# Two expert mixtures that weigh the inner units by router weights, with stationary second weights and one bank per group

## The edit

The router weights of a group are transposed on PE (WT0, WT1), copied by ACT to SBUF, stored to a scratch in memory, and read back spread over the partitions: each chunk gets a tile [128, 512] that holds on each partition the weight of that inner unit's expert for each token. POOL multiplies the silu output by it (in the second mixture: the hidden units of the second layer). Then the second-layer weights [128, 64] of a chunk are the stationary operand, the weighted hidden units [128, 512] the moving one. All 11 chunks of a group add up in one bank, even chunks in output partitions 0 to 63 and odd ones in 64 to 127, issued in pairs. ACT copies the bank to SBUF (MC), four products with `fold` (two identity matrices on top of each other) bring it back to tokens on the partitions and add the halves (MF), and DVE adds the residual. The second mixture does the same with three products per group (L3, LC, LF), and its bias is a product of the bias table with the transposed router weights. The u3 product of a chunk now comes two steps after its u1 product, and the second layer three or four steps after. The slots of all steps have new values.

```diff
-LAG0 = 2
+MIXES = NG * NCH
+LAG_U3, LAG_W2 = 2, 4
+NHID, NWB, NGATE = 6, 8, 3
...
         elif step == "M0":
-            if g < NG * NCH:
-                uses += [(("u1", g), 2 * (g % 2), 1), (("u3", g), 2 * (g % 2) + 1, 0)]
-            uses += [(("pair", q, j), 4 + j % 2, 1) for q, j, n, first, last in parts_after(g - LAG0) if first]
+            if g < MIXES:
+                uses.append((("u1", g), 2 * g % 3, 1))
+            if 0 <= g - LAG_U3 < MIXES:
+                uses.append((("u3", g - LAG_U3), (2 * g + 1) % 3, 0))
+            uses += [(("acc", c // NCH), 4, 1) for c in second_after(g) if c % NCH == 0]
...
-SPACING = {"first1": 8.5, "first2": 17, "first3": 25.5, "second1": 10.8, "second2": 21.6, "second3": 32.4,
-           "third1": 6.9, "third2": 13.8, "third3": 20.3,
-           "head": 2.2, "pair": 2.3, "chunk": 1, "piece": 0.9, "mix": 67.6}
+SPACING = {
+    "first1": 8.5, "first2": 17.17, "first3": 25.73, "second1": 10.61, "second2": 21.65, "second3": 32.33,
+    "third0": 0.73, "third1": 7.07, "third2": 19.91, "third3": 26, "head": 2.26, "pair": 1.95, "chunk": 1,
+    "piece": 0.96, "mix": 71.09,
+}
...
+        def second_read(eng, c):
+
+            if c % NCH == NCH - 1:
+                wait_full(eng, ("acc", c // NCH))
+            else:
+                eng.wait_ge(s.w2_ok, second_done(c))
...
+            def load_weights(c):
+
+                if c < NWB:
+                    if c < 4:
+                        wait_full(sp, ("s", 2, NH - 1))
+                    else:
+                        sp.wait_ge(s.qkpad_ok, NG)
+                else:
+                    sp.wait_ge(s.gw_ok, c - NWB + 1)
+                q = c // NCH
+                for e, lo, hi in loads_of(c):
+                    part = scratch[0, e, 512 * q:512 * q + 512]
+                    sp.dma_start(wb[c % NWB][lo:hi], part.partition_broadcast(hi - lo)).then_inc(wb_in[c % NWB], 16)
...
+                elif step == "L2":
+                    g, c = g
+
+                    if c == 0:
+                        sp.wait_ge(weights_out1[g], 16)
+                    if g:
+                        sp.wait_ge(s.hw_ok, 3 * (g - 1) + c + 1)
...
+                    for k in range(2):
+                        part = scratch[1, 2 * c + k, 512 * g:512 * g + 512]
+                        sp.dma_start(wb1[c][C * k:C * k + C], part.partition_broadcast(C)).then_inc(wb1_in[c], 16)
...
 POOL
-                    for q, j, n, first, last in parts_after(g - LAG0 - 1):
-                        if last and j:
-
-                            wait_read(pool, ("pair", q, j))
-                            if j > 1:
-                                pool.wait_ge(s.acc0_ok, 3 * q + j - 1)
-                            pool.tensor_tensor(acc[q], weighted[0] if j == 1 else acc[q], weighted[j],
-                                               ALU.add).then_inc(s.acc0_ok, 1)
+                    if g < MIXES:
+
+                        wait_read(pool, ("u1", g))
+                        pool.wait_ge(wb_in[g % NWB], landed(g))
+                        pool.tensor_tensor(gate[g % NGATE], gate[g % NGATE], wb[g % NWB], ALU.mult).then_inc(s.gw_ok, 1)
...
+                elif step == "L3":
 
                     g, c = g
...
+                    t = 3 * g + c
+                    wait_read(pool, ("h2c", g, c))
+                    pool.wait_ge(wb1_in[c], 32 * (g + 1))
+                    pool.tensor_tensor(hid2[t % 2], hid2[t % 2], wb1[c], ALU.mult).then_inc(s.hw_ok, 1)
...
 ACT
+                elif step == "MC":
+                    wait_full(act, ("acc", g))
+                    if g:
+
+                        wait_full(act, ("tok", g - 1))
+                    read(copy(acc_s, at(("acc", g))[:]), ("acc", g))
...
 DVE
-                read(tt(weighted[j], at(("pair", q, j))[:].rearrange("p (t e c) -> p t e c", t=GT, e=2),
-                        bc(grp(rs[0].w, q)[:, :, 2 * j:2 * j + 2], C), ALU.mult), ("pair", q, j))
-
-            def finish(q):
-
-                dve.wait_ge(s.acc0_ok, 3 * (q + 1))
-                tt(folded[q], acc[q][:, :, 0], acc[q][:, :, 1], ALU.add).then_inc(s.fold0_ok, 1)
-                dve.wait_ge(s.fold0_ok, q + 1)
-                dve.wait_ge(s.h12_ok, q + 1)
-                tt(grp(h2, q), folded[q], grp(h12, q), ALU.add).then_inc(s.h2_ok, 1)
...
+                    c = g - LAG_U3
+                    if 0 <= c < MIXES:
+                        if c >= NHID:
+
+                            second_read(dve, c - NHID)
+                        wait_full(dve, ("u3", c))
+                        dve.wait_ge(s.gw_ok, c + 1)
+
+                        tt(hid[c % NHID], at(("u3", c))[:], gate[c % NGATE], ALU.mult).then_inc(s.hid_ok, 1)
+                elif step == "MF":
+                    wait_full(dve, ("tok", g))
+                    dve.wait_ge(s.h12_ok, g + 1)
+                    tk = at(("tok", g))[:, 0:GT * C].rearrange("p (t c) -> p t c", t=GT)
+                    read(tt(grp(h2, g), tk, grp(h12, g), ALU.add), ("tok", g))
...
 PE
-                for i in range(GT):
-                    lo = 2 * C * i + C * (es[0] - 2 * j)
-                    ins = mm(at(key)[:, lo:lo + C * len(es)], hid[n][:, P * i:P * i + P],
-                             w2_sb[:, off + C * es[0]:off + C * (es[-1] + 1)], start=(first and i == 0))
...
+            def second(c):
+
+                q, n = divmod(c, NCH)
+                half = C * (n % 2)
+                if n == 0:
+                    wait_free(pe, ("acc", q))
+                ins = mm(at(("acc", q))[half:half + C, :], w2_sb[:, n], hid[c % NHID], start=(n < 2))
...
+                    for u, c, off in (("u1", g, 0), ("u3", g - LAG_U3, NCH * P)):
+                        if 0 <= c < MIXES:
+                            q, n = divmod(c, NCH)
+                            wait_free(pe, (u, c))
+                            if u == "u1" and c >= 2 + LAG_U3:
+
+                                pe.wait_ge(s.hid_ok, c - 1 - LAG_U3)
...
+                    pair = second_after(g)
+                    if pair:
+                        pe.wait_ge(s.hid_ok, pair[-1] + 1)
+                    for c in pair:
+                        second(c)
+                elif step in ("WT0", "WT1"):
...
+                    for i in range(GT):
+                        ins = pe.transpose(at(key)[0:e, P * i:P * i + P], rs[lay].w[:, GT * g + i], ident[:])
+                    written(ins, key)
+                elif step == "MF":
+                    wait_read(pe, ("acc", g))
+                    wait_free(pe, ("tok", g))
+                    for i in range(GT):
+                        ins = mm(at(("tok", g))[:, C * i:C * i + C], acc_s[:, P * i:P * i + P], fold[:], start=(i == 0))
+                    written(ins, ("tok", g))
...
                 elif step == "L3":
...
-                    mm(at(key)[:], ones33[:], bc_mid(b3_hl[:, P * c:P * c + P], GT))
-                    for i in range(GT):
-                        ins = mm(at(key)[:, P * i:P * i + P], hid2[(3 * g[0] + c) % 2][:, P * i:P * i + P],
-                                 mixp("ew3")[:, P * c:P * c + P], start=False)
...
+                        mm(at(key)[C:P, :], b3_sb[:], weights_T1[g % 2][:])
+                    pe.wait_ge(s.hw_ok, t + 1)
+                    half = C * (c % 2)
+                    ins = mm(at(key)[half:half + C, :], w3s[:, c, 0], hid2[t % 2], start=(c == 0))
```

More of the change, by code:

```diff
@@ L159, in bank_plan, with second_after @@
     return bank, full, free, done
-def parts_after(t):
-    if not 0 <= t < NG * NCH:
+def second_after(t):
+    c = t - LAG_W2
+    if not 0 <= c < MIXES or c % NCH % 2:
         return []
-    q, n = divmod(t, NCH)
-    return [(q, j, c, c == PAIR_CHUNKS[j][0], c == PAIR_CHUNKS[j][-1]) for j, c in PART_AFTER[n]]
-FIRST = {
[L175 to L180, removed]
+    return [c] if c % NCH == NCH - 1 else [c, c + 1]
@@ new lines, in second_done, with loads_of, landed @@
+def second_done(c):
+    return c - c // NCH + 1
+def loads_of(c):
+    kind, m = CHUNKS[c % NCH]
+    if kind == "f":
+        return [(m, 0, P)]
+    es = range(3 * m, min(3 * m + 3, NE0))
+    return [(e, REM * i, P if e == es[-1] else REM * i + REM) for i, e in enumerate(es)]
+def landed(c):
+    return 16 * sum(len(loads_of(k)) for k in range(c % NWB, c + 1, NWB))
+FIRST = {
+    "F0a": -8.74, "F0b": -8.08, "F0c": 6.68, "F0e": 7.85, "F0d": 10.73, "F1a": 12.32, "F1b": 17.23, "S": 19.46,
+    "N": 21.17, "T": 23.35, "V": 24.81, "F3a": 31.36, "F3b": 33.01, "F3c": 34.55, "F4a": 35.7, "F4e": 40.27,
+    "F4b": 45.6, "R0": 47.25, "WT0": 50.3,
@@ L198, in steps_in_order @@
+SPACING = {
[3 more added lines that the diff above has]
+}
 def steps_in_order():
-    steps = [(SPACING["mix"] + SPACING["chunk"] * t, "M0", t) for t in range(NG * NCH + LAG0 + 1)]
+    mix, chunk = SPACING["mix"], SPACING["chunk"]
+    steps = [(mix + chunk * t, "M0", t) for t in range(MIXES + LAG_W2)]
@@ L201, in steps_in_order @@
     for g in range(NG):
+        last = NCH * g + NCH - 1 + LAG_W2
```

(145 more changed lines are left out.)

142 lines of the change are left out of this document (71 added, 71 removed), and 3 rows, old and new, of the table SECOND.

## The computation

```python
# layer 0
flat = _rmsnorm(x, ln2_w).reshape(-1, Cx)
probs = jax.nn.softmax(flat @ router_w.T, axis=-1)
tp, ti = jax.lax.top_k(probs, TOPK)                      # TOPK = 2
tp = tp / (jnp.sum(tp, axis=-1, keepdims=True) + 1e-09)
weights = jnp.sum(tp[..., None] * jax.nn.one_hot(ti, NE, dtype=flat.dtype), axis=1)
for e in range(NE):                                      # NE = 8
    hh = jax.nn.silu(flat @ w1[e].T) * (flat @ w3[e].T)
    out = out + weights[:, e:e + 1] * (hh @ w2[e].T)
# layer 1
rh = jax.nn.relu(features @ router_w1 + router_b1)
expert_logits = jax.nn.softmax(rh @ router_w2 + router_b2, axis=-1)
top_w, top_i = jax.lax.top_k(expert_logits, TOP_K)       # TOP_K = 2 of E = 6
routing_weights = jax.nn.softmax(top_w, axis=-1)
h1 = jax.nn.relu(jnp.einsum('bsd,edh->bseh', features, expert_w1) + expert_b1)
h2 = jax.nn.relu(jnp.einsum('bseh,ehf->bsef', h1, expert_w2) + expert_b2)
expert_out = jnp.einsum('bsef,efo->bseo', h2, expert_w3) + expert_b3
sel = jnp.take_along_axis(expert_out, top_i[:, :, :, None], axis=2)
combined = jnp.sum(sel * routing_weights[..., None], axis=2)
```

## Where the time went without the edit

| | before |
|---|---|
| median of 3 runs | 341.37 us |
| lowest to highest | 339.23 to 345.14 us |
| span of the profiled execution | 335.3 us |
| PE busy (matmuls) | 252.3 us, 75% |
| PEld busy (weight loads) | 202.9 us, 61% |
| DVE busy | 182.7 us, 54% |
| ACT busy | 137.7 us, 41% |
| POOL busy | 100.3 us, 30% |
| DMA | 4.78 MB |

### One profiled run, no edit

How to read it: one execution, slowest core, us unless ns; L and a number is a source line. 1 busy time by engine, 2 the same in 40 slices (tenths; PEclk the granted TensorE clock), 3 DMA queues, 4 the chain that set the end, 5 groups by cost and what they waited for, 6 DMA issues and landing times.

```text
span 335.3 us, 4584 instructions
## 1 busy us (share of the span) xinstructions
PE 252.3 (75%) x1588; PEld 202.9 (61%) x1596; DVE 182.7 (54%) x444; ACT 137.7 (41%) x370; POOL 100.3 (30%) x141
## 2 busy tenths in 40 slices
PE   1264278355788888965999999989997955997982
PEld 1143146145677777854999987977887742564541
DVE  4955991543444443472486543744465574265875
ACT  1206340235868686634453246343533423333210
POOL 8515010573436262411003131311133122031333
PEclk9999995756999999995999999979999955999998
DMA  6600000000000000000000000000000000000001
GB/s 192 281 0 1 2 0 0 0 2 2 0 2 0 0 4 0 2 0 0 2 0 2 0 4 0 2 0 0 2 0 2 0 1 0 2 1 0 16 18 31
DMA packets 3683, 4.78 MB, mean 14 GB/s; under 512 B 2491, under 2 KB 2765, under 8 KB 3533
## 3 DMA queue, kind: packets, MB, share of 16 engines
q1 hardware_dynamic: 3264, 3.67, 3.4%
q10 hardware_dynamic: 301, 0.81, 0.7%
q0 software_dynamic: 96, 0.01, 0.1%
HBM read 3.97 MB, written 0.52 MB: 13 GB/s over the span
## 4 chain that ended last, share of the span: by engine, by line
PE 51%; DVE 25%; ACT 8%; POOL 7%; issue 6%; DMA 1%; POOLq 0%; DVEq 0%; ACTq 0%
PE bank L1240 44%; POOL ninv L579 3%; PE bank L1356 2%; DVE mcol L865 2%; PE bank L1417 2%; ACT later L797 1%; DMA mcol_i<-mask_col 1%; DVE ynorm L1011 1%; DVE arena L881 1%; DVE smax L1143 1%; PE bank L1396 1%; DVE xhl L1017 1%; DVE later L1086 1%; DVE arena L1177 1%; DVE w_l L962 1%
## 5 line engine op out<-in xcount | busy, mean ns | idle before, releaser
L1240 PEld LDWEIGHTS bank<-w_sb,arena 128*128 128x128 f32 x416 | 53.6, 193 | 3.8
L1177 DVE TENSOR_TENSOR arena<-bank,later 128x512 f32<-128x512 f32 x44 | 30.2, 691 | 42.9 <-ACT later L797 37.1
L1240 PE MATMUL bank<-w_sb,arena 128*128 128x64 f32 (+1 forms) x416 | 52.0, 272 | 0.0
L1240 PE MATMUL bank<-xT,w_h 128*128 128x512 f32 x88 | 40.0, 454 | 1.2 <-ACT xT L646 0.8
L797 ACT ACTIVATE later<-bank 128x512 f32<-128x512 f32 x44 | 26.0, 596 | 35.5 <-PE bank L1240 35.3
L1240 PE MATMUL bank<-xT,w_l 128*128 128x512 f32 x88 | 36.1, 410 | 0.0
L763 ACT ACTIVATE arena<-bank,smax_n 128x128 f32<-128x128 f32 x64 | 22.6, 367 | 18.4 <-DVE smax_n L1145 18.4
L1356 PE MATMUL bank<-ident,xhl 128*128 128x128 f32 x48 | 10.0, 346 | 22.7 <-DVE xhl L1017 22.7
L611 POOL TENSOR_TENSOR arena<-arena,sinv 128x512 f32<-128x512 f32 x16 | 16.9, 1057 | 27.9 <-DVE sinv L1150 27.9
L571 POOL TENSOR_SCALAR nve<-nss 128x4 f32<-128x4 f32 x16 | 3.5, 220 | 66.6 <-DVE nss L1006 66.2
L1143 DVE TENSOR_REDUCE smax<-bank 128x4 f32<-128x512 f32 x16 | 11.1, 691 | 21.0 <-PE bank L1240 21.0
(11 more groups left out here) (288 smaller groups left out, 545.2 us busy)
## 6 DMA issues: line engine op xcount, KB each, us to landing
later<-w SPq DMA_DIRECT2D x1, 1408.0 KB, 10.0
arena<-x_row SPq DMA_DIRECT2D x4, 256.0 KB, 6.9
mix_w<-mixw ACTq DMA_DIRECT2D x1, 598.5 KB, 7.4
w_sb<-w SPq DMA_DIRECT2D x1, 512.0 KB, 10.5
out<-h SPq DMA_DIRECT2D x4, 128.0 KB, 2.0
ffn_w<-ffnw SPq DMA_DIRECT2D x1, 117.0 KB, 7.3
att_w<-attw ACTq DMA_DIRECT2D x1, 112.8 KB, 5.7
tok_w<-tokw ACTq DMA_DIRECT2D x1, 82.5 KB
```

What stands on the lines that cost most here:

```text
L1177: tt(hid[n], at(("u3", g))[:], gate[g % 3], ALU.mult).then_inc(s.hid_ok, 1)
L1240: return pe.matmul(o, l, r, start=start, stop=True, skip_group_check=True)
```

## Measured

Change in run time: +1.9%.

The changed kernel takes 346.81 us (median of 4 runs, 346.0 to 347.6), beside 340.32 us for the kernel before in the same session. The ratio is 1.0192, with a 95% interval of 1.0147 to 1.0237: slower, by about 2%. The forecast was 330 us, on the other side of the time before.

The account below looks back on a forecast made before the run. TensorE was taken to bound the kernel where the mixtures run. TensorE's 8 us, plus 1 for shorter last additions, minus 3 at the end gave 6 us off serially, some 26 with overlap; predicted 330 us, between 313 and 348.

Parts of the forecast that it names:

- a shorter second layer on TensorE saves 17 us, and up to 20 more if neighbouring products overlap: Second layer on TensorE: 44 products taking 40 us replace 52 parts taking 57 us; up to 20 us more with overlap.
- the overlap: Neighbouring second-layer products writing different halves of the output partitions run together on TensorE: up to 20 us, two chances in five.
- third products with their bias: The later mixture's third products, 13.9 us of matmuls, get 4 us shorter with the bias folded in.
- folds: Eight new folds of eight loads on TensorE cost about 1.09 us each, 9 us.
- transposes: Eight new sets of transposes cost about 4 us.
- the better case: Neighbouring second-layer products overlap on TensorE, up to 20 us beyond the serial saving of some 8; some 26 us off the time.
- what TensorE saves comes off the time: TensorE bounds the kernel where the mixtures run, so its savings shorten the time: 6 us serially, some 26 with overlap.
- GpSimd is no bound yet: Weighing moved from VectorE to GpSimd: 56 passes of 1.27 us, 71 us over about 150, no bound yet.
- strongest opposite case: Products don't overlap, GpSimd's passes delay VectorE's normalisation chains, the last router batch's groups queue behind the trip: about 350 us.
- the trip: Router weights through memory: a store and a spread of about 2 us each, hidden at the start, exposed at the end.
- at the end the trip and the weighing of up to six chunks cost some 3 us net: Behind the last router weights at 318.6 us, the trip through memory and weighing up to six chunks add some 3 us.

## Looking back

### Why the prediction was wrong

The main cause of the slowdown is the new form of the second mixture, and the largest part of it that one edit shows is the bank that its first two products now share. With the first mixture changed and the second put back, the kernel took 0.992 times the time before (interval 0.989 to 0.996), against 1.019 for the whole change. With nothing but the second mixture's first products moved to a bank of their own, the whole change took 1.001 times (0.994 to 1.008). So 1.8 of the 2.7 points that the second mixture costs hang on that bank, give or take 0.8. In one bank, the first product of a chunk waits until VectorE has read the second product of another: 3.63 us a chunk, and 2.5 with the bank apart.

- Step "a shorter second layer on TensorE saves 17 us, and up to 20 more if neighbouring products overlap": the direction was right and the overlap, given two chances in five, came, but the size failed. A pair took 1.01 us and a single product 1.00. The forecast took 1.09 us for each of the 52 parts before, 57 us, from the weight loads of one part. In a row such a part took 0.81 us from its start to that of the next product, and 0.89 where two parts follow each other. By an estimate from these starts, 44 parts at 0.81 and 8 at 0.89 make 43 us before, and 20 pairs and 4 single products at 1.01 make 24: 19 us saved where 37 were forecast. The other terms: third products with their bias 1.8 us off (4 forecast), folds 9.1 us more (9), transposes 6.0 us more (4). So TensorE's net saving was some 5 us, and not the 28 of the better case. Its busy time as a whole didn't fall: 252.3 us before, 254.7 after, at mean clocks of 0.916 and 0.906.
- Step "what TensorE saves comes off the time": this failed for the first mixture. With it alone in the new form the time fell by 0.8%, 2.7 us. From its first hidden chunk to its last TensorE was busy for 101.6 of 106.7 us before, and for 91.2 of 111.1 us after: 10.4 us less work and 14.8 us more standing still. Over the first twelve chunks, 27.6 us where it was 22.1, the waits are 3.6 us for ScalarE's silu, 2.2 of them behind the store of router weights that ScalarE waited for, and 2.8 us for the router weights themselves, as their transposes stand in TensorE's program. Over the others they are 13.2 us, where they were 4.9, above all for VectorE's and ScalarE's passes in layer 1's chains, which TensorE meets in its own order of steps. That these waits carry the gain away is read from the traces. By experiment, GpSimd's passes cost some 4 us. A second tile for the transposed router weights, so that ScalarE need not wait for the store, brought 1.7 us in two executions, which may be chance.
- Step "GpSimd is no bound yet": true of its busy share, 144 us of 344, but its passes held others up. With those of the first mixture cut to 8 of 512 columns the kernel took 1.007 times the time before (1.002 to 1.013), and a VectorE pass that took 1.38 us took 0.41. The forecast had this only in its strongest opposite case, of about 350 us. That time came nearest, but by luck in two of its three grounds: the products did overlap, and the trip was not the cost.
- Step "at the end the trip and the weighing of up to six chunks cost some 3 us net": the failed step that turned the sign. The distance from the last router weights to the end grew from 16.7 to 30.9 us; as the weights came 5.0 us earlier, 9.2 us of the 14.2 are left in the traces. The forecast read the work behind the weights as a sum of durations, and never asked in which bank each product lands: the wait for VectorE in the shared bank, 4.2 us of the distance, is not in its sum. The trip through memory, which it did price, was not the cost: without it in the tail the time was 1.021 times that before (1.012 to 1.030).
- The other 10 us of that distance, 26.7 us with the bank apart against 16.7, are mostly TensorE's own work. It is busy for 21.6 us behind the weights with the bank apart, and for 9.3 before the change; the trip shows there as one wait of 0.75 us. Behind the weights come five first, six second and six third products of the second mixture's chunks, where it was one, three and four. A third product now needs the weights, the two buffers of hidden units are held until it is done, and the second products stand behind the transposes of these weights in TensorE's program. This is read from the traces; no run took the transposes out of the way or added a buffer.

### What to carry to other kernels

List for each buffer and bank who shares it after the change, not only how long each instruction takes: a bank given up to one stage can close a ring of waits in another. Price an instruction in a full pipeline by the distance from its start to the next one's start; its own duration counts the overlap twice. When an engine's work falls in a program that interleaves several chains in a fixed order, ask which wait ends next before counting the gain. A factor moved ahead of the product makes everything behind it wait for that factor; where the factor comes last, as the router weights do here, the old order with the factor at the end had work to fill the wait.

### What the runs showed of the hardware

The granted clock of the tail differed much between executions whose work ahead of it was nearly the same. In the trace without the trip it was 0.50 from 312 to 330 us, which is 1.2 GHz, where the changed kernel's had 0.91; what made the difference is open, as executions of one kernel differed too:

```profile
312.00:330.00 18.00, 14.94 (x24) 4.35 (x24) 2.25 (x5) 3.23 (x5) 2.55 (x2) 0.50 0.08 31
```

One float32 product of 512 columns took 2.04 us there and 1.10 us at 320.5 us in the changed kernel. In the 12 us ahead, from 300 to 312 us, PE had been busy for 8.75 us, and for 9.92 us in the changed kernel. A part of the changed kernel's tail was slow as well: from 313.6 to 317 us its clock was 0.69, and such a product took 1.98 us. A store of 16 KB issued behind spreads of 256 KB each took 5.45 us; the first such store, ahead of them, took 1.45 us.
